# A transformer tower on one core: reordered work between the token values and the selective scan

## What was changed

- `combine` is split: the obstacle cost and the maximum are added up ahead (`obstacle_and_max`), the factor 1/C moves into the logarithm, and behind the last logarithm one addition is left.
- TensorE transposes the first half of `V`, projects x of the first two quarters, and only then waits for the second half. The first quarter's `x_rows`, `dt` and `B_columns` come ahead of the other two x products.
- The four z products move behind pair 2 of the scan (two at `i` = 3, two at `i` = 4), in PSUM banks 7 and 6 by turns. Their SiLUs move into ScalarE's list behind the decays of octet 1, with a load of the SiLU table and one back.
- Octet 0's C goes to another place (`C_first`), since `VT` is needed longer; octet 2's C waits for the z products.
- GpSimd's table sums wait for the whole of `V`. `joint` is stored ahead of C of quarters 1 to 3. Two small VectorE instructions for the routes move to pair 12.

A later semaphore is renamed from `z_done` to `first_done`; these lines are left out.

```diff
@@ -207,6 +207,13 @@
               [late[:, k * 2 * K:(k + 1) * 2 * K] for k in range(2)]]
         Bdiag = [late[:, 4 * K + k * 2 * K:6 * K + k * 2 * K].rearrange("p (j n r) -> p j n r", j=4, n=NS)
                  for k in range(2)]
+        C_first = wsel[:, 0, 1, GROUPS // 4:GROUPS // 2].rearrange("p g h -> p (g h)")\
+            .rearrange("p (n t) -> p n t", n=STATES)
+
+        def C_spread(o):
+
+            return Cwide[o % 2] if o else C_first
+
         small = [x[:].rearrange("p t d -> p (t d)") for x in (h, centered, squares)]
         gam, mean_a, mean_b, lng = (small[0][:, k * TG * C:(k + 1) * TG * C] for k in range(4))
         inv, sq_a, sq_b, csum = (small[1][:, k * TG * C:(k + 1) * TG * C] for k in range(4))
@@ -325,18 +332,20 @@
             store_C(0)
             for o in range(OCTETS):
                 if o == 1:
-                    for x in range(1, QUARTERS):
-                        store_C(x)
-
                     sp.wait_ge(sem("table_ready"), NL)
                     sp.dma_start(joint, table).then_inc(sem("joint_stored"), 16)
                     sp.wait_ge(sem("expsum_ready"), UNITS)
+                    for x in range(1, QUARTERS):
+                        store_C(x)
+
                 if o % 4 == 0:
                     sp.wait_ge(sem("C_rest" if o else "C_stored"), 16 * (QUARTERS - 1) if o else 16)
                 if o >= 2:
                     for d in range(2):
                         sp.wait_ge(sem(f"hC_ready{d}"), 2 * (o - 1))
-                sp.dma_start(Cwide[o % 2].rearrange("p n t -> p (n t)"),
+                if o == 2:
+                    sp.wait_ge(sem("z_done"), CHUNKS)
+                sp.dma_start(C_spread(o).rearrange("p n t -> p (n t)"),
                              C_rows[o:o + 1].broadcast_to([P, STATES * CHUNK])).then_inc(sem(f"C_wide{o % 2}"), 16)
                 if o >= 2:
                     if o == 2:
@@ -451,6 +460,7 @@
                     centres_sum(1)
 
             pool.wait_ge(sem("table_loaded"), 2 * 16)
+            pool.wait_ge(sem("V_ready"), QUARTERS)
             for l in range(NL):
                 pool.tensor_tensor(table[:, l], table[:, l], WsT[:, l, :].unsqueeze(1).broadcast_to([HID, E, HID]),
                                    ALU.add).then_inc(sem("table_ready"), 1)
@@ -461,7 +471,7 @@
                 q, o, pr = i // 8, i // 2, i % 2
                 if pr == 0:
                     pool.wait_ge(sem(f"C_wide{o % 2}"), (o // 2 + 1) * 16)
-                c = Cwide[o % 2].rearrange("p n (b t) -> p b n t", t=L)[:, 2 * pr:2 * pr + 2]
+                c = C_spread(o).rearrange("p n (b t) -> p b n t", t=L)[:, 2 * pr:2 * pr + 2]
                 for d in range(2):
                     x = hs[d][o % 2][:, pr * K:(pr + 1) * K].rearrange("p (b n t) -> p b n t", b=2, n=STATES)
                     pool.wait_ge(sem(f"scanned{d}"), i + 1)
@@ -561,7 +571,8 @@
 
             def log_sum(q):
                 act.wait_ge(sem("expsum_ready"), 8 * (q + 1))
-                act.activation(expsum[:, 4 * q:4 * q + 4], expsum[:, 4 * q:4 * q + 4], ACT.Ln).then_inc(sem("lnsum_ready"), 1)
+                act.activation(expsum[:, 4 * q:4 * q + 4], expsum[:, 4 * q:4 * q + 4], ACT.Ln,
+                               scale=1.0 / C).then_inc(sem("lnsum_ready"), 1)
 
             high_x(0)
             square_x(0)
@@ -611,12 +622,12 @@
                     softplus_ln(1)
                 if n >= 13 and n % 8 == 5:
                     log_sum((n - 13) // 8)
+            act.wait_ge(sem("V_turned"), 1)
+
+            act.activation(VT[:, 0:HALF], banks(4, 6, D), ACT.Copy).then_inc(sem("VT_a"), 1)
             log_sum(3)
 
 
-            act.wait_ge(sem("V_turned"), 1)
-
-            act.activation(VT[:, 0:HALF], banks(4, 6, D), ACT.Copy).then_inc(sem("VT_a"), 1)
             act.wait_ge(sem("mamba_loaded"), 8 * 16)
             act.activation(Aneg[:], Aneg[:], ACT.Exp).then_inc(sem("A_exp"), 1)
             def by_bank(q):
@@ -630,13 +641,11 @@
                 ins.then_inc(sem("u_turned"), 1)
 
             for c in range(CHUNKS):
-                act.wait_ge(sem("xz_done"), c + 1)
+                act.wait_ge(sem("x_done"), c + 1)
                 act.activation(u[:, c * BANK:(c + 1) * BANK], ps[:, c, :], ACT.Silu).then_inc(sem("u_ready"), 1)
-            act.wait_ge(sem("u_ready"), CHUNKS)
-            by_bank(0)
-            for c in range(CHUNKS):
-                act.wait_ge(sem("xz_done"), CHUNKS + c + 1)
-                act.activation(zg[:, c * BANK:(c + 1) * BANK], ps[:, 4 + c, :], ACT.Silu).then_inc(sem("z_ready"), 1)
+                if c == 1:
+                    act.wait_ge(sem("u_ready"), 1)
+                    by_bank(0)
             act.preload_act_table_set("natural_log_exp_and_others")
 
             def softplus(q):
@@ -686,7 +695,15 @@
                     decays(o, d)
                 if q + 1 < QUARTERS:
                     if o % 4 == 1:
+                        if q == 0:
+                            act.wait_ge(sem("u_ready"), CHUNKS)
                         by_bank(q + 1)
+                    if o == 1:
+                        for c in range(CHUNKS):
+                            act.wait_ge(sem("z_done"), c + 1)
+                            act.activation(zg[:, c * BANK:(c + 1) * BANK], ps[:, 7 - c % 2, :], ACT.Silu)\
+                               .then_inc(sem("z_ready"), 1)
+                        act.preload_act_table_set("natural_log_exp_and_others")
                     if o % 4 == 2:
                         act.wait_ge(sem("B_done"), q + 2)
                         if q:
@@ -838,24 +855,31 @@
                     log_density(n + 3)
 
 
-            pe.wait_ge(sem("exp_done"), UNITS)
-            for hf in range(2):
+            def turn_V(hf):
                 pe.wait_ge(sem("V_ready"), 2 * (hf + 1))
+                if hf:
+                    pe.wait_ge(sem("VT_a"), 1)
                 for i in range(TILES // 2):
-                    mm = pe.transpose(ps[0:D, 4 + 2 * hf + i // 4, (i % 4) * P:(i % 4) * P + P],
+                    mm = pe.transpose(ps[0:D, 4 + i // 4, (i % 4) * P:(i % 4) * P + P],
                                       V[:, hf * (TILES // 2) + i, :], ident[:])
                 mm.then_inc(sem("V_turned"), 1)
-            pe.wait_ge(sem("mamba_loaded"), 8 * 16)
-
-            for c in range(CHUNKS):
-                if c % 2 == 0:
-                    pe.wait_ge(sem("VT_b" if c else "VT_a"), 1)
+
+            def project_x(c):
+                pe.wait_ge(sem("VT_b" if c >= 2 else "VT_a"), 1)
                 pe.matmul(ps[:, c, :], WinT[:, 0:DI], VT[:, c * BANK:(c + 1) * BANK],
-                          start=True, stop=True).then_inc(sem("xz_done"), 1)
-
-            for c in range(CHUNKS):
-                pe.matmul(ps[:, 4 + c, :], WinT[:, DI:2 * DI], VT[:, c * BANK:(c + 1) * BANK],
-                          start=True, stop=True).then_inc(sem("xz_done"), 1)
+                          start=True, stop=True).then_inc(sem("x_done"), 1)
+
+            def project_z(c):
+
+                if c == 0:
+                    pe.wait_ge(sem("sp_abs"), 1)
+                    pe.wait_ge(sem("sp_relu"), 1)
+                elif c == 1:
+                    pe.wait_ge(sem("Bdiag_ready"), 4)
+                else:
+                    pe.wait_ge(sem("z_ready"), c - 1)
+                pe.matmul(ps[:, 7 - c % 2, :], WinT[:, DI:2 * DI], VT[:, c * BANK:(c + 1) * BANK],
+                          start=True, stop=True).then_inc(sem("z_done"), 1)
 
             def x_rows(q):
                 pe.wait_ge(sem("u_ready"), q + 1)
@@ -867,8 +891,8 @@
                     pe.wait_ge(sem("duT_ready"), q)
                 elif q == 1:
                     pe.wait_ge(sem("Bdiag_ready"), 4)
-                else:
-                    pe.wait_ge(sem("z_ready"), 3)
+                if q == 1:
+                    pe.wait_ge(sem("z_ready"), 4)
                 pe.wait_ge(sem("u_turned"), q + 1)
                 for j in range(4):
                     mm = pe.matmul(ps[:, 6, j * NS:(j + 1) * NS], du[:, j * P:(j + 1) * P], WxB[:],
@@ -876,9 +900,9 @@
                 mm.then_inc(sem("B_done"), 1)
 
             def dt(q):
-                if q == 0:
-                    pe.wait_ge(sem("z_ready"), 4)
-                else:
+                if q == 1:
+                    pe.wait_ge(sem("z_ready"), 3)
+                if q:
                     pe.wait_ge(sem("sp_abs"), q)
                     pe.wait_ge(sem("sp_relu"), q)
                 pe.wait_ge(sem("xdbl_ready"), q + 1)
@@ -922,16 +946,27 @@
                                        start=(j == 0), stop=(j == 1), skip_group_check=True)
                 mm.then_inc(sem("filled"), 1)
 
-            for q in range(QUARTERS):
+            pe.wait_ge(sem("exp_done"), UNITS)
+            turn_V(0)
+            pe.wait_ge(sem("mamba_loaded"), 8 * 16)
+            project_x(0)
+            project_x(1)
+            turn_V(1)
+            x_rows(0)
+            dt(0)
+            B_columns(0)
```

(44 more changed lines are left out.)

## The computation

```python
# values: D = 64 numbers per token, C = 32 centres
V = OBS_W * obstacle_cost(x) + logsumexp(lp, axis=centres) - log(32)

# Mamba block on h = V, 2048 tokens x 64
xz = h @ W_in.T
x, z = split(xz, 2)                      # 128 channels each
x = silu(x)
x_dbl = x @ W_xproj.T                    # 16 dt, 16 B, 16 C columns
dt = softplus(x_dbl[:, :16] @ W_dt.T + b_dt)
# forward and backward scans over 64 steps, 16 states:
#   h = exp(dt * A) * h + (dt * x) * B ;  y = sum_n C * h + D * x
zg = silu(z)
y = concat([y_f * zg, y_b * zg])
g = sigmoid((y.mean(axis=1) @ W_global.T + b_global) @ W_gate.T + b_gate)
h = layernorm(h + (y * g) @ W_out.T)
# routed feed-forward: relu(h @ (Ws[l] + Wr[l, e]) + ... + h), two layers, then attention and experts
```

## The kernel as it stood

| | |
|---|---|
| median of 3 runs | 639.78 us (639.23 to 641.95) |
| the profiled execution, its own time | 641.05 us |
| its span in the trace | 639.2 us |
| busy: TensorE, VectorE | 488.4 us, 420.4 us |
| busy: ScalarE, GpSimd | 297.3 us, 314.6 us |

### Its profile

One profiled execution on the slowest core, in us unless ns is written; L12 is line 12 of the kernel. 1 busy time (PEld: TensorE's weight loads), 2 busy tenths in 40 slices (PEclk: granted clock), 3 DMA queues, 4 the chain that ended last, 5 costly groups with the idle time before them and its releaser, 6 DMA issues.

```text
span 639.2 us, 6978 instructions
## 1 busy us (share of the span) xinstructions
PE 488.4 (76%) x2108; PEld 369.1 (58%) x2108; DVE 420.4 (66%) x504; ACT 297.3 (47%) x556; POOL 314.6 (49%) x235
## 2 busy tenths in 40 slices
PE   0475647297498998998999799989786649999930
PEld 0454546132276775775778667989555526656620
DVE  6365756944769989889896451141356657868856
ACT  2265535433963854854740131010242319989921
POOL 4489787920588998898897010000102004445500
PEclk9987768756598997997999655555555559999975
DMA  7899080003342242232240523100000000000001
GB/s 150 145 206 193 7 98 1 0 0 140 132 165 83 82 166 83 98 150 82 105 151 26 123 84 89 35 1 1 0 1 0 2 0 0 2 0 0 0 0 33
DMA packets 31631, 42.07 MB, mean 66 GB/s; under 512 B 7474, under 2 KB 25074, under 8 KB 29042
## 3 DMA queue, kind: packets, MB, share of 16 engines
q1 hardware_dynamic: 30882, 41.31, 25.1%
q10 hardware_dynamic: 720, 0.40, 0.2%
HBM read 32.65 MB, written 2.75 MB: 55 GB/s over the span
## 4 chain that ended last, share of the span: by engine, by line
PE 47%; issue 21%; POOL 10%; DVE 8%; DMA 6%; SPq 5%; ACT 2%; POOLq 0%; DVEq 0%; ACTq 0%
PE ps L902 19%; PE ps L1015 9%; POOL hx L498 6%; DMA features<-parts 6%; PE ps L919 5%; SPq L249 3%; PE ps L992 2%; SPq L264 2%; PE ps L910 1%; POOL arena L390 1%; PE ps L1002 1%; POOL parts L373 1%; PE ps L853 1%; PE ps L857 1%; PE ps L824 1%
## 5 line engine op out<-in xcount | busy, mean ns | idle before, releaser
L661 ACT ACTIVATE arena<-arena,Aneg 128x252 f32<-128x252 f32 x256 | 102.6, 492 | 17.7 <-DVE scanbufs L1319 13.0
L468 POOL TENSOR_TENSOR scanbufs<-scanbufs,arena 128x1024 f32<-128x1024 f32 x32 | 75.7, 2366 | 47.9 <-DVE scanbufs L1319 47.9
L498 POOL TENSOR_TENSOR hx<-arena,hx 128x512 fp32r<-128x512 f32 x32 | 41.3, 1290 | 81.6 <-ACT hx L788 81.6
L1319 DVE TENSOR_TENSOR_SCAN wsel<-arena,ps 128x1024 f32<-128x1024 f32 x32 | 72.5, 2266 | 10.5 <-PE ps L902 10.3
L468 POOL TENSOR_TENSOR wsel<-wsel,arena 128x1024 f32<-128x1024 f32 x32 | 77.0, 2405 | 4.3 <-DVE wsel L1319 4.3
L1319 DVE TENSOR_TENSOR_SCAN scanbufs<-arena,ps 128x1024 f32<-128x1024 f32 x32 | 72.6, 2269 | 4.5 <-PE ps L919 4.3
L902 PE MATMUL ps<-scanbufs,ident 128*128 128x256 f32 x256 | 64.8, 410 | 0.0
L902 PEld LDWEIGHTS ps<-scanbufs,ident 128*128 128x128 f32 x256 | 52.0, 207 | 14.2 <-issue 6.8
L902 PE MATMUL ps<-wsel,ident 128*128 128x256 f32 x256 | 58.9, 383 | 0.0
L1468 DVE TENSOR_TENSOR arena<-arena,ps 128x512 f32<-128x512 f32 x64 | 44.0, 688 | 20.3 <-ACT arena L777 13.4
L813 PE MATMUL ps<-blockdiag,features 112*128 112x256 f32 x128 | 26.5, 343 | 39.5 <-DMA features<-parts 39.3
(11 more groups left out here) (210 smaller groups left out, 828.2 us busy)
## 6 DMA issues: line engine op xcount, KB each, us to landing
arena<-C_rows SPq DMA_DIRECT2D x16, 1024.0 KB, 4.8
wsel<-joint SPq DMA_DIRECT2D x64, 128.0 KB, 2.7
features<-parts SPq DMA_DIRECT2D x24, 256.0 KB, 9.1
arena<-in_WrT SPq DMA_DIRECT2D x1, 2048.0 KB, 9.6
joint<-arena SPq DMA_DIRECT2D x1, 2048.0 KB, 7.3
w<-in_w SPq DMA_DIRECT2D x3, 512.0 KB, 6.1
arena<-in_xT SPq DMA_DIRECT2D x4, 256.0 KB, 5.0
arena<-in_x SPq DMA_DIRECT2D x1, 1024.0 KB, 13.8
```

What stands on the lines that cost most here:

```text
L468: pool.tensor_tensor(x, x, c, ALU.mult).then_inc(sem(f"hC_ready{d}"), 1)
L498: pool.tensor_tensor(hx[:, n % 4, 1], hg[:, n % 4], hx[:, n % 4, 0].bitcast(F32), ALU.subtract)\
L661: ins = act.activation(decay[d][o % 2][:, :, n, lo:lo + L - 1], src[:, :, lo:lo + L - 1], ACT.Exp, scale=Aneg[:, d, e * STATES + n:e * STA ...
L1319: dve.tensor_tensor_scan(h_, a, x, 0.0, ALU.mult, ALU.add).then_inc(sem(f"scanned{d}"), 1)
```

## On the chip

The kernel now needs 0.65% more time.

The changed kernel takes 645.61 us (median of 17 runs, 642.03 to 649.07), the kernel before 641.41 us (17 runs, 639.23 to 642.67). The ratio is 1.0065, with a 95% interval of 1.0043 to 1.0087: it is slower, by about 4 us.

A forecast was written before the change was run, and what follows sets the result against it. The chain between the last logarithm and the first scan, with no second engine at work for long, was to shrink: 17 us won, 5 given back, 0.5 for collisions, about 11.5 us less; 628 us, 621 to 634 in 8 of 10.

The forecast's parts named there:

- the scan starts 17 us earlier: Front, between last logarithm and first scan: shorter VectorE steps, z moved out and an earlier dt start the scan 17 us earlier.
- 7 us behind the last logarithm: Two VectorE steps of 3.42 and 4.60 us become one addition under 1 us with GpSimd idle; about 7 us go.
- 7 for z: The z products, 7.03 us, leave the chain ahead of the scan.
- 3 at the first softplus: The first softplus waits 3.79 us behind the table load for dt; dt now comes before the load, saving about 3 us.
- the way to the other side: GpSimd's table sums stretch the first quarter's VectorE steps: 9 us won in front, z and held decays cost 10; 641 us.
- z in the scan: Fifth pair: two z products precede its fill, and ScalarE holds octet 2's decays, then needs SiLUs and a table load; 5 us delay.

## Looking back

### Why the prediction was wrong

**The outcome and its main cause.** 628 us were forecast and 645.61 measured, 4 us slower than before. The main cause of that is where GpSimd's table sums were put: held until V is whole, they run beside the first quarter's VectorE steps. A step on 32 columns (`Aneg`) took 2.93 us and two on 128 columns (`diagD`) 3.98 us; with the sums held a little longer, until the first `x_dbl` is copied, the same steps took 0.16 and 0.59 us, the scan started 7.72 us earlier, and the kernel took 640.92 us, as much as the kernel before (641.11 us beside it). With the two route instructions moved as well it took 636.09 us, less than the kernel before. Held sums alone make up 4.7 of the 17.6 us between forecast and measurement; most of the rest lies in the terms below.

**The step that failed: the scan starts 17 us earlier.** It was added up from 7 us behind the last logarithm, 7 for z and 3 at the first softplus. The scan started 5.65 us earlier, so 11.35 us are missing, and 7.72 of them came back when the sums were held. Of these, 6.09 us are the stretched steps themselves: the copy of the first `x_dbl` came at 130.41 us instead of 136.50. The other 1.6 lie behind that copy, where TensorE's granted clock was higher: 0.68 over 131.1 to 138.4 us, after 0.87 us of idle time, against 0.50 over 137.2 to 146.7 us in the changed kernel, after 7.23 us of it (0.50 is 1.2 GHz, 1.00 is 2.4 GHz, and a figure between is a stretch at both). The forecast did see that sums beside VectorE had stretched two steps to 3.42 and 4.60 us, and named the same collision as the way to the other side, with 641 us. But it gave "slower" a chance of 0.03. The change moved the sums to where other short VectorE steps were just as critical, and that was to be read from the kernel: the copy of the first `x_dbl` stands in VectorE's list behind `Aneg` and `diagD`.

**A term of that sum that did not come: the softplus.** Without the stretch the sum nearly holds as a whole: with the sums held, the last logarithm and the scan's start are 27.96 us apart, against 43.44 before, so 15.5 of the 17 us. The steps behind the logarithm went from 8.0 us to one of 0.43 us, and z left the front. But from the whole V to the first softplus 10 us less were forecast (7 for z, 3 because `dt` comes ahead of the table load), and it was 6.6 less, 15.02 us for 21.65. The idle time of 3.79 us was gone, and the time was not: `dt` was through at 132.24 us, while the softplus began at 138.43, because ScalarE's list has the SiLUs of the other two x products and the table load ahead of it. No run put them behind it.

**A smaller term of the front.** The last logarithm starts at 122.47 us instead of 120.44. In the timeline of the changed kernel a new step, the addition of obstacle cost and maximum, stands between VectorE's maxima of two late units; before, no step of that length stood there:

```profile
111.52 1.37 DVE L1267 SCALAR_TENSOR_TENSOR arena<-arena 128x256 f32<-128x256 f32 x1
...
112.81 1.21 DVE L1254 TENSOR_REDUCE arena<-ps 128x32 f32<-128x1024 f32 x1
```

The later maximum starts the chain of its unit, which the rest waits for. The two maxima start 4.24 us apart (108.57 and 112.81) instead of 2.95 (109.06 and 112.01). From the last maximum to the last logarithm it took 7.93 us instead of 6.70, with TensorE's granted clock over 116 to 120 us at 0.50 instead of 1.00; in the two traces of the changed order in which that clock was 1.00 (with z back in front, and with sums and routes both moved) it took 6.62 and 6.61. So some 1.3 us go with the new step and 1.2 with the clock, and half a microsecond had been won ahead of both. This is read from the traces; no run moved that step alone.

**z in the scan: right mechanism, 5 us put for 7.46.** 5 us were forecast for the z products and the held decays. From the fourth pair to the backward half of the fifth the lag (a scan instruction's start minus that of the same one before) grew by 7.46 us: 5.69 at the forward scan, where the decays came late, as forecast, and 1.77 at the backward one, where TensorE's additions of the states came late; these took 4.61 us instead of 3.62. With z back in front the scan started 6.78 us later and that growth was gone, so the move of z won nothing: 643.68 us without it, 645.61 with it. The forecast took off 7.03 us for z in front and gave 5 back, where 6.78 and 7.46 were measured for the same work.

**What was not counted: two tiny instructions at the thirteenth pair.** The step on 16 x 64 values for the routes took 2.36 us beside GpSimd's product, and the next pair started with a lag of 4.44 us instead of 1.86, 2.58 us more. The jump is in all three traces that have these instructions there (2.58 to 2.59 us), and in neither of the two that have them ahead of the scan. With both instructions back ahead of the scan the lag at the end of the scan fell from 6.00 to 2.71 us in the trace, and the median from 645.61 to 644.04 us; that difference of 1.6 us is not clear of the noise.

**What stays open.** Behind the fourteenth pair the changed kernel loses another 1.7 us at the twenty-first pair, where TensorE was busy throughout and its granted clock over 282 to 286 us was 0.65 instead of 1.00. The same jump appears with the sums alone held (0.70 over 278 to 282 us) and with z alone in front (0.57 over 282 to 286 us), and not in the two kernels that have the routes ahead of the scan. Each of these is one execution, and which step of the order calls the slower clock was not tried.

### What to carry to other kernels

Before a piece of work on GpSimd is moved "out of the way", list the VectorE steps that will now run beside it, however short: here a step of 0.16 us held the critical path for 2.93, since it ended only with the GpSimd instruction beside it. Work moved off one chain into a loop where the same engine sets the pace is paid for again there, with the order-bound steps of the other engines on top; price the place it goes to as closely as the place it leaves.

### What the runs showed of the hardware

- Some VectorE steps within SBUF waited for the end of the GpSimd instruction beside them: `Aneg` started at 129.55 us and ended at 132.48, and the second table sum ended at 132.43; the two `diagD` steps then ended at 136.38, behind the cast of 132.39 to 135.98. A copy out of PSUM took 1.22 us beside the sums and 1.22 without them. The Trainium skill, in SBUF — State Buffer, section "SBUF: two separate sides", says that VectorE and GpSimd share a pair of ports as an exclusive lock, held for a whole instruction while the other one fully blocks, and it says this of VectorE operations in a two-port mode, or with two inputs in SBUF against a GpSimd operation that reads SBUF. The trace agrees in the wait, with 2.93 us for 0.16; in which mode a step ran it does not show.
- In GpSimd's idle time the addition of 256 columns took 0.43 us; the same addition, an earlier quarter's, took longer beside the halving, 1.38 us. Not every step within SBUF waits: a sum over 512 columns took 0.69 us beside the halving, and 0.67 us with GpSimd idle:

```profile
116.50 1.38 DVE L1274 TENSOR_TENSOR arena<-arena 128x256 f32<-128x256 f32 x1
...
117.91 0.69 DVE L1260 TENSOR_REDUCE arena<-arena 128x32 f32<-128x512 f32 x1
```

- A shift by 2.6 us at the fourteenth pair went with another granted clock of TensorE some 40 us later. The changed kernel's two stretches, and after them the same two with the route instructions ahead of the scan (TensorE's busy time, granted clock):

```profile
245.00:260.00 15.00, 10.39 (x34) 0.66 0.26 88
280.00:290.00 10.00, 10.00 (x44) 0.83 0.28 106
```

```profile
245.00:260.00 15.00, 12.01 (x48) 0.77 0.27 88
280.00:290.00 10.00, 10.00 (x49) 1.00 0.39 133
```

TensorE is busy throughout 280 to 290 us in both. Ahead of it, over 245 to 260 us, it was busy for 10.39 us at 0.66 in the one and for 12.01 us at 0.77 in the other. With the sums alone held, where the fourteenth pair starts 5.7 us earlier, the same stretches moved by that much have the same figures as in the changed kernel: 10.37 us at 0.66 over 239.3 to 254.3 us, and 0.83 over 274.3 to 284.3.
